# A mixture-of-experts layer: the high halves of the expert weights made by another engine, and one transfer issued earlier

## The edit

The high parts of experts 1 to 7 are made by ScalarE, as an activation with the function Identity and a scale of 64, behind the second gelu of the tiles that HIGH_AT lists. GpSimd makes those of expert 0 only. VectorE's low parts are spread anew over the tiles, each one tile behind its high part. The transfer of w2 goes ahead of the store of the outputs, and that of b2 stays behind it.

```diff
@@ -37,7 +37,8 @@
 EPS = 1e-5
 PIECES = ((0, 4), (4, NT))
 
-LOW_AT = ((), (), (0,), (1, 2), (3,), (4,), (5, 6), (7,))
+HIGH_AT = ((0,), (1,), (2,), (3,), (4,), (5,), (6, 7), ())
+LOW_AT = ((), (0,), (1,), (2,), (3,), (4,), (5,), (6, 7))
 TURN = 4
 WS = 64.0
 PASSES = 4
@@ -451,6 +452,8 @@
 
             def load_w2(e, s):
                 sp.dma_start(w2[:, s], w2_d[bass.ds(e, 1)].rearrange("a (k p) d -> p (a k) d", p=P)).then_inc(s_w2[s], 16)
+
+            def load_b2(e, s):
                 sp.dma_start(b2b[:, s, :], b2_d[bass.ds(e, 1), :].to_broadcast([P, D])).then_inc(s_b2[s], 16)
 
             def load_rows(e, s):
@@ -459,6 +462,7 @@
             for s in range(2):
                 load_w1(s, s)
                 load_w2(s, s)
+                load_b2(s, s)
             sp.wait_ge(s_disp, 16 * NCH)
             for s in range(2):
                 load_rows(s, s)
@@ -474,8 +478,9 @@
                     load_rows(e + 2, s)
                     sp.wait_ge(s_wl, NQ * (e + 1))
                     load_w1(e + 2, s)
+                    load_w2(e + 2, s)
                     store(e, s)
-                    load_w2(e + 2, s)
+                    load_b2(e + 2, s)
             for s in range(2):
                 store(E - 2 + s, s)
             for k in range(4):
@@ -529,8 +534,7 @@
 
             vx(nc.gpsimd.memset(scale[:], WS))
             gp.wait_ge(s_n2[0], 1)
-            for s in range(2):
-                weights_high(s, 16)
+            weights_high(0, 16)
 
             gp.wait_ge(s_zero, 32)
             for s in range(B):
@@ -539,11 +543,6 @@
             for c in range(NCH):
                 gp.indirect_dma_start(out=buf_d, out_offset=bass.IndirectOffsetOnAxis(ap=dsti[:, c:c + 1], axis=0),
                                       in_=x[:, c, :], in_offset=None).then_inc(s_disp, 16)
-            with gp.Fori(1, E // 2) as i:
-                for s in range(2):
-                    gp.wait_ge(s_eo, CT * (2 * i + s - 1))
-                    weights_high(s, 16 * (i + 1))
-
             for s in range(2):
                 gp.wait_ge(s_eod[s], 16 * (E // 2 + 1))
             for c in range(NCH):
@@ -679,7 +678,18 @@
             nc.scalar.activation(t3[:].rearrange("p c e -> p (c e)"), t3[:].rearrange("p c e -> p (c e)"), ACT.Exp).then_inc(s_ex, 1)
 
             nc.scalar.activation(warm_up[:], eps[:], ACT.Gelu)
-            def gelu(e, s):
+
+            def weights_high(e, s, loads, j):
+
+                full, high, _, q = QUARTERS[j]
+                if j % 4 == 0:
+                    act.wait_ge((s_w1 if j == 0 else s_w2)[s], loads)
+                if j == 4 and not (isinstance(e, int) and e < 2):
+                    act.wait_ge(s_eo, CT * (e - 1))
+                nc.scalar.activation(high[:, s, q], full[:, s, q], ACT.Identity, scale=WS).then_inc(s_wh, 1)
+
+            def gelu(i, s, more):
+                e = 2 * i + s
                 act.wait_ge(s_b1e, e + 1)
                 for f in range(FT):
                     bank = S[0][:, (f % 2) * 512:(f % 2) * 512 + CAP]
@@ -687,10 +697,17 @@
                     nc.scalar.activation(hh[:, f, :], bank, ACT.Gelu, bias=b1e[:, s, f:f + 1], scale=1 / WS)
                     act.wait_ge(s_hl, FT * e + f + 1)
                     nc.scalar.activation(hT[:, f % 2, :], bank, ACT.Gelu, bias=b1e[:, s, f:f + 1], scale=1 / WS).then_inc(s_ge, 1)
-
-            with act.Fori(0, E // 2) as i:
+                    if more:
+                        for j in HIGH_AT[f]:
+                            weights_high(e + 1, 1 - s, 16 * (i + s + 1), j)
+
+            gelu(0, 0, True)
+            gelu(0, 1, True)
+            with act.Fori(1, E // 2 - 1) as i:
                 for s in range(2):
-                    gelu(2 * i + s, s)
+                    gelu(i, s, True)
+            gelu(E // 2 - 1, 0, True)
+            gelu(E // 2 - 1, 1, False)
 
         @block.vector
         def _(dve):
```

## The program it belongs to

```python
# x: (2, 1024, 256) float32; E = 8 experts, C = 384 rows each, F = 1024 hidden
probs = softmax(layernorm(x) @ router_w.T)
chosen_e, chosen_p = argmax(probs), max(probs)
buf = zeros(E, C, D).at[chosen_e, pos_c].add(x_flat * kept)
h  = gelu(einsum('ecd,edf->ecf', buf, w1) + b1)
eo = einsum('ecf,efd->ecd', h, w2) + b2
y  = eo[chosen_e, pos_c] * (chosen_p * kept)
```

## Where the time went without the edit

| | |
|---|---|
| three runs | 535.48, 540.45, 544.28 us |
| profiled execution | 535.87 us, its span 534.0 us |
| granted TensorE clock, mean | 0.883 |
| TensorE busy | 376.0 us (70%) |
| VectorE busy | 343.0 us (64%) |
| ScalarE busy | 215.7 us (40%) |
| GpSimd busy | 162.2 us (30%) |
| a gelu of 128x384, L687 / L689 | 581 / 574 ns, 64 of each |
| a GpSimd product of 128x512, KB / r | 1,392 / 1,561 ns, 32 of each |
| a weight quarter's low part, VB (L1070) | 1,186 ns mean, 32 of them |
| chain that ended last, by engine | PE 45%, DVE 30%, issue 15%, POOL 3%, DMA 3%, ACT 2% |

### One profiled run, no edit

One profiled execution on the slowest core, in us unless ns is written; L12 is line 12 of the kernel. 1 busy time (PEld: TensorE's weight loads), 2 busy tenths in 40 slices (PEclk: granted clock), 3 DMA queues, 4 the chain that ended last, 5 costly groups with the idle time before them and its releaser, 6 DMA issues.

```text
span 534.0 us, 11737 instructions
## 1 busy us (share of the span) xinstructions
PE 376.0 (70%) x4338; PEld 292.4 (55%) x4338; DVE 343.0 (64%) x830; ACT 215.7 (40%) x400; POOL 162.2 (30%) x192
## 2 busy tenths in 40 slices
PE   2888788888878878888547600798788779779500
PEld 2587577676766666766336600465556546556300
DVE  6876457666666777677647540288798797885222
ACT  1255455555555555555224500243434334334200
POOL 5098000000000000000039165008447555570073
PEclk9979989999999999999855555699999999999855
DMA  8970000000000000000000012406336246120045
GB/s 240 377 276 1 0 2 4 1 0 0 0 0 0 0 0 0 0 0 0 1 2 0 2 69 93 162 2 227 106 120 225 73 154 193 58 94 29 31 138 177
DMA packets 26220, 38.13 MB, mean 71 GB/s; under 512 B 1779, under 2 KB 22618, under 8 KB 25943
## 3 DMA queue, kind: packets, MB, share of 16 engines
q1 hardware_dynamic: 23792, 32.87, 18.5%
q0 software_dynamic: 1536, 4.20, 2.4%
q10 hardware_dynamic: 871, 0.78, 0.6%
HBM read 27.35 MB, written 10.49 MB: 71 GB/s over the span
## 4 chain that ended last, share of the span: by engine, by line
PE 45%; DVE 30%; issue 15%; POOL 3%; DMA 3%; ACT 2%; DVEq 1%; ACTq 1%; POOLq 0%
PE S L1123 13%; PE S L1501 8%; PE S L1489 7%; PE X L1123 6%; DVE qT L1086 4%; DVE VB L1070 4%; DVE rlo L854 4%; PE X L1306 3%; DVE hT L871 3%; POOL qT L550 3%; PE S L1191 2%; DVE xn L1019 2%; PE S L1450 1%; DVE x L908 1%; DMA b1r<-b_dram 1%
## 5 line engine op out<-in xcount | busy, mean ns | idle before, releaser
L618 ACT ACTIVATE r<-S 128x768 f16<-128x768 f32 (+1 forms) x160 | 107.2, 703 | 90.6 <-PE S L1123 90.6
L1501 PE MATMUL S<-r,qT 128*128 128x256 f16 x384 | 74.2, 275 | 26.1 <-DVE qT L1086 25.9
L687 ACT ACTIVATE qT<-S,b1e 128x384 f16<-128x384 f32 x64 | 37.2, 581 | 127.8 <-PE S L1489 127.8
L1086 DVE TENSOR_TENSOR qT<-hT,qT 128x384 f16<-128x384 f32 x64 | 53.2, 832 | 39.4 <-ACT hT L689 39.2
L1123 PE MATMUL S<-partsT,nega 128*128 128x128 bf16 x640 | 53.4, 222 | 18.3 <-DVE partsT L884 14.8
L528 POOL TENSOR_TENSOR KB<-w,scale 128x512 f16<-128x512 f32 x32 | 43.6, 1392 | 73.7 <-PE S L1501 64.2
L519 POOL TENSOR_TENSOR rest<-delta 128x16 f32<-128x16 f32 x16 | 3.4, 215 | 203.1 <-DVE delta L895 203.1
L1501 PEld LDWEIGHTS S<-r,qT 128*128 128x128 f16 x384 | 37.6, 98 | 43.9 <-DVE qT L1086 32.9
L1123 PEld LDWEIGHTS S<-partsT,nega 128*128 128x128 bf16 x640 | 38.9, 98 | 30.7 <-DVE partsT L884 17.5
L1501 PE MATMUL S<-w2l,qT 128*128 128x256 f16 x192 | 52.6, 274 | 0.0
L528 POOL TENSOR_TENSOR r<-w,scale 128x512 f16<-128x512 f32 x32 | 49.0, 1561 | 11.0 <-DMA w<-w_dram 11.0
(11 more groups left out here) (180 smaller groups left out, 709.5 us busy)
## 6 DMA issues: line engine op xcount, KB each, us to landing
w<-w_dram SPq DMA_DIRECT2D x16, 1024.0 KB, 8.6
dispatch_rows<-x SPq DMA_DIRECT2D x2, 1536.0 KB, 16.0
bufr<-dispatch_rows SPq DMA_DIRECT2D x8, 384.0 KB, 6.7
expert_rows<-eo SPq DMA_DIRECT2D x8, 384.0 KB, 3.0
x<-x_dram SPq DMA_DIRECT2D x4, 512.0 KB, 10.9
out_dram<-x SPq DMA_DIRECT2D x4, 512.0 KB, 3.4
b2b<-b_dram SPq DMA_DIRECT2D x8, 128.0 KB, 7.4
cst<-cst_dram SPq DMA_DIRECT2D x1, 352.5 KB, 2.8
```

What stands on the lines that cost most here:

```text
L618: nc.scalar.activation(rh[:, s, a * P:b * P], S[s][:, a * P:b * P], ACT.Relu).then_inc(fast.relu[s], 1)
L687: nc.scalar.activation(hh[:, f, :], bank, ACT.Gelu, bias=b1e[:, s, f:f + 1], scale=1 / WS)
L1086: nc.vector.tensor_tensor(hl[:, f, :], hT[:, f % 2, :], hh[:, f, :], ALU.subtract).then_inc(s_hl, 1)
L1501: last = mm(S[1][:, 512 * t:512 * t + D], h[:, f, t * P:(t + 1) * P], w2_part(w, s, f), start=f == 0 and n == 0, stop=f == FT - 1 and n == 2)
```

## Expected

The prediction took VectorE and TensorE in turn to pace experts 1 to 6, VectorE being slowed by GpSimd. It summed 23 + 2 - 2 = 23 us, from 540.45 to 517 us, with a range of 511 to 525.

## Timing with the edit

Faster: a run takes 5.0% less time than it did.

The kernel takes 513.75 us (median of four runs, 510.62 to 515.66) against 540.03 us before (also four runs): a ratio of 0.9503, with a 95% interval of 0.9459 to 0.9547, or 26.3 us less. The profiled execution took 513.24 us, its span is 511.4 us.

A forecast was written before the change was run, and what follows sets the result against it.

The forecast's parts named there:

- The main cause: Experts 1 to 6: VectorE is slow because GpSimd works beside it; its low-part operation takes 677 to 1,765 ns.
- Expert 0 as the measure: Experts 1 to 6: falling from 21.2 us each to expert 0's 17.4 us saves 6 x 3.8 = 23 us.
- The normalization: Ahead of the router: GpSimd's second set of eight products goes, saving 2 us over three or four iterations.
- ScalarE's added work: Seven experts: two products behind tile 6 and two low parts ahead of output additions cost 0.3 us each, 2 us back.
- Table reloads: ScalarE, gelu to Identity and back: 1.28 us a load, twice in 49 places, near 630 us; slower by over 2%: 0.03.
- The order of the transfers: Transfer issued earlier: it has a whole expert to land in and adds nothing.

## Looking back

### Why the prediction was right, and which of its terms were off

**The main cause.** Before, GpSimd's products ran beside VectorE's work in experts 1 to 6 and held it up: a subtraction of 0.55 us took up to 1.62 us, a low part of 0.68 us up to 1.77 us. The subtractions are on the path that ends the expert: TensorE's second layer stood idle behind them for 25.9 us before and 4.6 us after. With GpSimd's products gone from these experts, each expert takes 17.30 us instead of 21.19, 23.3 us in all. That it is GpSimd's activity, and not the hand-over of its results, is shown by the kernel after the change with the same GpSimd products put back into these experts for nobody to read: 536.6 us, with 21.27 us for each of them. TensorE's granted clock was 1.00 there before and after. And with all of the change but the change of engine, the kernel takes 539.33 us against 541.15 us for the kernel before on the same chip (ratio 0.998, interval 0.9945 to 1.0015).

**Expert 0 as the measure (right).** The prediction took expert 0, the one expert in which weights are split while GpSimd makes none, as the pace of all. It forecast 6 x 3.8 = 23 us; 6 x 3.89 = 23.3 us came. Such a control inside one's own trace, the same work with and without the suspect, is worth more than any estimate of single operations: VectorE's busy time fell by (105.74 - 72.11) / 6 = 5.6 us per expert, the time only by 3.9.

**The normalization (right in kind, small in size).** GpSimd's second set of eight products (the high parts of expert 1) no longer runs beside it, for which 2 us were forecast, over three or four iterations of two chunks. The stretch from the first normalized chunk to the last index fell from 33.1 to 29.7 us, 3.4 us. It was three iterations, and what each gives back was put too low: from the first chunk of one to the first of the next it is 3.78 us before (291.01 to 294.79) and 2.68 us after (293.81 to 296.49), so 1.1 us each and not the 0.5 to 0.7 us of the forecast. With idle products on GpSimd put back there alone the stretch took 31.3 us, so the direction is shown; it took the full 33.1 us where GpSimd still made the real high parts of both sets, in the kernel with all of the change but the change of engine.

**ScalarE's added work (the term that was wrong).** The forecast took back 0.3 us per expert, 2 us in all, for tile 6 with its two products and for the two low parts ahead of the output additions. None of it came: experts take 17.26 to 17.30 us, against 17.40 for expert 0 before. The forecast set a tile's two gelus and one product, 1.75 us by their durations, against about 2 us of TensorE's work. By its timeline ScalarE is occupied for 1.57 us of 1.95, since its instructions overlap by some 0.1 us, and 0.39 us stay free. For tile 6 it set 2.35 us against the same 2 us. ScalarE is occupied for 2.10 us there (388.63 to 390.73), and the next gelu starts 2.23 us after the last. It did so before, too, in expert 0, where ScalarE had no products and waited 1.18 us for TensorE; so the second product fills idle time. Why that bank comes later than the others was not tried. Without this term, and with 3.4 us for the normalization, the sum is 26.7 us, and 26.3 were measured. The forecast of 517 us was 3 us too high for these two terms.

**Table reloads (a rival that did not happen).** The forecast named a slower kernel, if going from gelu to Identity and back reloaded ScalarE's table at 1.28 us a load. The trace after has the same four table loads as before. The Trainium skill, ScalarE: Activation LUTs, section "Table sets: the hidden batching unit", says that cheap functions, identity among them, are in every set; the trace agrees, with 56 products between gelus and no load.

**The order of the transfers (right).** Issuing the transfer of w2 ahead of the store was forecast to add nothing, and does nothing: with the old order put back in the new kernel the time is 513.16 us.

**What holds VectorE up.** The operations held up longest gained roughly one GpSimd product each. A GpSimd product of a weight quarter took 1.26 us at its shortest, and a low part beside such products up to 1.76 us (0.68 us alone); a GpSimd product with the constant tile as both operands took 1.04 us at its shortest, and a low part beside those up to 1.52 us. The neighbour is 0.22 to 0.23 us shorter and the victim 0.24 us. The hold-up goes both ways: the product of 1.26 us took up to 1.79 us in the same run. The Trainium skill, SBUF — State Buffer, section "Who interferes with whom", states a rule for this: VectorE and GpSimd share a pair of SBUF ports under an exclusive lock, taken by an operation of VectorE in a two-port mode, or with two inputs in SBUF when GpSimd's instruction reads SBUF, and the one that comes second blocks until the first is done. The trace agrees in three points: the added time follows the length of the neighbour's instruction, in the two lengths measured; a copy of 128x8 numbers goes from 0.16 to 1.23 us; and VectorE's casts from PSUM kept their 0.5 us beside GpSimd, as the trace of the kernel before shows. There, GpSimd's four products run from 409.14 to 415.83 us:

```profile
409.14 6.69 POOL L528 TENSOR_TENSOR r<-w,scale 128x512 f16<-128x512 f32 x4 [1.93 <-DMA w<-w_dram]
...
411.42 1.62 DVE L1086 TENSOR_TENSOR qT<-hT,qT 128x384 f16<-128x384 f32 x1
412.96 1.76 DVE L1070 SCALAR_TENSOR_TENSOR VB<-w,KB 128x512 f16<-128x512 f32 x1
414.64 1.01 DVE L1077 CAST xh<-X 128x384 f16<-128x384 f32 x2
```

The lock itself was not observed. It is the reading that fits these durations.

### What to carry to other kernels

Before giving GpSimd "free" work, look in the timeline at the minimum and the maximum duration of VectorE's operations of one shape: a spread such as the 677 to 1,765 ns here can be waiting that the busy time hides. Where ScalarE has gaps that the work fits in (here it is occupied for 1.57 us of the 1.95 us that a tile takes), it was the better place: its reads and writes left VectorE's low parts at 0.68 us throughout. Price such a move by a stretch of the same trace in which the suspect is absent, not by VectorE's busy time, part of which is absorbed by its idle time.

### What the runs showed that was not expected

- GpSimd's operands matter to its neighbour. Eight products with one constant tile as both operands cost 10.6 us, eight with a weight quarter as one operand, behind the waits for the transfers, cost 22.9 us (536.6 - 513.75), at equal count, shape and types. The shortest durations of the two are 1.04 and 1.26 us. Why one tile read twice is quicker was not tried.
- Four idle products per expert cost nothing that the kernel's time shows (514.16 us; 1.9 us in the stretch of six experts), eight cost 10.6 us: with four, 1.2 of the 1.5 us that VectorE's operations grew by per expert went into its idle time.
